# Factorization machine on one core: chunks of twelve tiles in four buffers, TensorE's program as one loop, y on VectorE alone

## Chip, cores, metric

One NeuronCore of a Trainium2 chip. The metric is the device time of one execution in microseconds, taken as the median of several runs.

## The reference

```python
# x: 1024 x 50000 int32 (0 or 1), V: 50000 x 64 float32, bias: 50000 x 1, g_bias: scalar
xf = x.astype(V.dtype)
xv = xf @ V
sum_sq = jnp.sum(xv * xv, axis=-1)
sq_sum = xf @ jnp.sum(V * V, axis=-1)
y = g_bias + xf @ bias + (0.5 * (sum_sq - sq_sum))[:, None]
```

## The kernel before

The host lays x out transposed, still as int32, so that the vocabulary runs over the 128 partitions. A tile is 128 vocabulary rows by 1024 batch columns; there are 391 of them. 48 chunks of 8 tiles (`GROUP`) make up 384, and 7 tail tiles come last, in six pieces (`PIECES`). Each tile is multiplied as eight matmuls, one for each block of 128 batch rows: the block of x is the stationary operand, and the moving one is the tile's row of weights, 198 columns: V split in three bfloat16 parts of 64 columns, each with a column for c = bias - 0.5 * sum(V * V). All products are added up in four PSUM banks (`acc`).

**GpSimd** issues every load of x (L242, the last chunk in two halves at L246, the pieces at L254). These DMAs turn int32 into bfloat16 on the way: a chunk row of 32 KB in memory becomes 16 KB in the partition. Six buffers `x_bf` (`SLOTS`) hold chunks; chunk c is issued once TensorE and VectorE are done with chunk c - 6. The pieces have a buffer of their own, `x_tail`.

**SyncE** issues the loads of V: 16 loads of three chunks each (L199) into two buffers, the tail's V (L202), g_bias (L203), and at the end the store of y (L208).

**VectorE** prepares the weights of chunk c + 2 (`split`, eleven instructions, L306 to L326), and checks each two tiles of x with a running maximum over the raw bits (`check`, L333), so that values over 255 are noticed. Its order is written out by hand: two checks, the split, two checks. In the tail it folds the maximum (L378), checks the last chunk and two pieces in narrow steps (L384), adds up the three parts of each bank (`sum_parts`, L412), reduces squares that ScalarE made (L416), and forms y (L422).

**ScalarE** works in the tail alone: squares of four of the pieces for the same check (L263), squares of the sums and the linear term (L268, L271). A flag is made of all checks (L436, L439), summed over partitions by one matmul (L516) and reduced (L445); each engine then loads it and skips a slower exact path, which these inputs never need.

**TensorE** (L483) is written out for the first six chunks, a loop of six passes over the next, and written out again for the last six. A body waits for the chunk's weights and for the chunk.

The constants at the top and the functions `load_v`, `sub_landed`, `check`, `prepare_ahead`, `finish_y` and `body_products` are what the change touches.

Of the kernel before, what the change touches and what calls it, by code (L numbers as in the profile page):

```python
# [5 lines left out]
ALU = mybir.AluOpType  # L6
# [10 lines left out]
F = 64  # L17
# [13 lines left out]
BODY_SUBS = SLOTS * SUBS  # L31
TILES = -(-VOCAB // P)
CHUNKS = TILES // GROUP
BODIES = CHUNKS // SLOTS
TRIPLES = CHUNKS // TRIPLE
# [4 lines left out]
assert CHUNKS % SLOTS == 0 and SLOTS % W_SLOTS == 0 and SLOTS == 2 * TRIPLE and TRIPLE == W_SLOTS  # L40
# [4 lines left out]
LAST_PARTS = 2  # L45
# [16 lines left out]
HALF_PIECE = [2, 5]  # L62

SQUARED = [0, 1, 4, 5]
# [8 lines left out]
CONSTANTS = W_SLOTS + 7  # L73
# [7 lines left out]
def fm_kernel(nc, x_main, x_lead, x_mid, x_end, v_triples, v_all, g_bias, out):  # L81

    with ExitStack() as ctx:
# [6 lines left out]
        x_bf = [sb(f"x_bf{s}", [P, X_WORDS], BF16) for s in range(SLOTS)]  # L90
        x_tail = sb("x_tail", [P, TAIL * BATCH], BF16)
        v_in = [sb(f"v_in{s}", [P, TRIPLE * V_WORDS], F32) for s in range(V_SLOTS)]
        v_tail = sb("v_tail", [P, TAIL * VB], F32)
# [15 lines left out]
        xv_sq = sb("xv_sq", [P, COLS, F], F32)  # L109
        sum_sq = sb("sum_sq", [P, COLS], F32)  # L110
        linear = sb("linear", [P, COLS], F32)
        g_sb = sb("g_sb", [P, 1], F32)
        y_sb = sb("y_sb", [P, COLS], F32)
        x_wide = sb("x_wide", [P, X_WORDS], I32)
# [13 lines left out]
        last_part_landed = [sem(f"last_part_landed{k}") for k in range(LAST_PARTS)]  # L128
        v_landed = [sem(f"v_landed{s}") for s in range(V_SLOTS)]
        piece_landed = [sem(f"piece_landed{i}") for i in range(len(PIECES))]  # L130
        v_tail_landed = sem("v_tail_landed")
        g_landed = sem("g_landed")
        constants_set = sem("constants_set")
        x_checked = sem("x_checked")
# [3 lines left out]
        w_tail_ready = sem("w_tail_ready")  # L138
        step_summed = sem("step_summed")
        bank_summed = sem("bank_summed")  # L140
# [4 lines left out]
        linear_ready = sem("linear_ready")  # L145
        squares_summed = sem("squares_summed")
        y_ready = sem("y_ready")
        y_stored = sem("y_stored")
        rows_flagged = sem("rows_flagged")
# [20 lines left out]
        def v_of(s):  # L170
            return v_in[s // TRIPLE % V_SLOTS][:, s % TRIPLE * V_WORDS:(s % TRIPLE + 1) * V_WORDS]

        def sub_landed(engine, body, s, k, last):
            if last and s == SLOTS - 1:
                if k % (SUBS // LAST_PARTS) == 0:
                    engine.wait_ge(last_part_landed[k // (SUBS // LAST_PARTS)], 16)
            elif k == 0:
                engine.wait_ge(x_landed[s], (body + 1) * 16)

        def piece_bf(i):  # L180
            t, n, rows, lo, cols, at = PIECES[i]
            return x_tail[0:rows, at:at + n * cols]

# [6 lines left out]

        block = ctx.enter_context(nc.Block())

        @block.sync
        def _(sp):
            def load_v(t):

                if t >= V_SLOTS:
                    sp.wait_ge(w_ready, (t - V_SLOTS + 1) * TRIPLE)
                sp.dma_start(v_in[t % V_SLOTS][:, :], v_triples[t, :, :]).then_inc(v_landed[t % V_SLOTS], 16)  # L199
# [11 lines left out]
            with sp.If(wide > 0):  # L211
                def load_wide(c):
                    sp.dma_start(x_wide[:, 0:X_WORDS], x_main[c, :, 0:X_WORDS]).then_inc(wide_x_landed, 16)
                    sp.dma_start(v_wide[:, :], v_all[c, :, :]).then_inc(wide_v_landed, 16)
# [19 lines left out]
        def _(pool):  # L234

            for c in range(CHUNKS):
                s = c % SLOTS
                if c >= SLOTS:
                    pool.wait_ge(step_summed, (c - SLOTS + 1) * SUBS)
                    pool.wait_ge(x_checked, (c - SLOTS + 1) * SUBS)  # L240
                if c < CHUNKS - 1:
                    pool.dma_start(x_bf[s][:, :], x_main[c, :, :]).then_inc(x_landed[s], 16)  # L242
                else:
                    for k in range(LAST_PARTS):
                        words = slice(k * X_WORDS // LAST_PARTS, (k + 1) * X_WORDS // LAST_PARTS)
                        pool.dma_start(x_bf[s][:, words], x_main[c, :, words]).then_inc(last_part_landed[k], 16)  # L246
            for i, (t, n, rows, lo, cols, at) in enumerate(PIECES):
# [6 lines left out]
                pool.dma_start(piece_bf(i), src).then_inc(piece_landed[i], 16)  # L254

        @block.scalar
        def _(act):
# [8 lines left out]
            def square_bank(k):  # L266
                act.wait_ge(xv_ready, k + 1)
                nc.scalar.activation(bank_of(xv_sq, k), bank_of(xv, k)[:, :, 0:F], ACT.Square).then_inc(squared, 1)  # L268

            def linear_bank(k):  # L270
                nc.scalar.activation(linear[:, 2 * k:2 * k + 2], bank_of(xv, k)[:, :, F],  # L271
                                     ACT.Identity, bias=g_sb[:, :]).then_inc(linear_ready, 1)

            act.wait_ge(constants_set, CONSTANTS)
            act.wait_ge(g_landed, 16)
            sum_squares(0, SQUARED[0])
            sum_squares(1, SQUARED[1])
            for k in (0, 1):
                square_bank(k)
                linear_bank(k)  # L280
            sum_squares(2, SQUARED[2])
            sum_squares(3, SQUARED[3])
            square_bank(2)
            square_bank(3)
            linear_bank(2)
            linear_bank(3)
# [13 lines left out]
        def _(dve):  # L300
# [27 lines left out]
            def check(body, s, k, last):  # L328
                done = body * BODY_SUBS + s * SUBS + k
                sub_landed(dve, body, s, k, last)  # L330
                if not isinstance(done, int) or done > 0:
                    dve.wait_ge(x_checked, done)
                nc.vector.tensor_tensor(top_bits[:, :], top_bits[:, :], x_sub(s, k).bitcast(U16),  # L333
                                        ALU.max).then_inc(x_checked, 1)

            def prepare_ahead(body, s, first, last):
                c = body * SLOTS + s
                ahead = s + AHEAD
                if last and ahead >= SLOTS:
                    return  # L340

                if ahead % TRIPLE == 0:
                    dve.wait_ge(v_landed[ahead // TRIPLE % V_SLOTS], (body + 1 + ahead // SLOTS) * 16)

                if not first or s >= 1:
                    dve.wait_ge(step_summed, c * SUBS)
                split(v_of(ahead % SLOTS), w_bf[ahead % W_SLOTS], GROUP, prep_step, (c + AHEAD) * PREP_STEPS, w_ready)
# [11 lines left out]
            nc.vector.memset(top_bits[:, :], 0).then_inc(constants_set, 1)  # L359
            nc.vector.memset(square_sums[:, :], 0.0).then_inc(constants_set, 1)  # L360
            nc.vector.memset(ones[:, :], 1.0).then_inc(constants_set, 1)
            nc.vector.memset(zeros[:, :], 0.0).then_inc(constants_set, 1)
            nc.vector.memset(term_weights[0:F, :], 0.5).then_inc(constants_set, 1)
            nc.vector.memset(term_weights[F:VB, :], 1.0).then_inc(constants_set, 1)
            dve.wait_ge(constants_set, CONSTANTS)
            dve.wait_ge(v_landed[0], 16)
            for c in range(AHEAD):
                split(v_of(c), w_bf[c], GROUP, prep_step, c * PREP_STEPS, w_ready)
            dve.wait_ge(v_tail_landed, 16)
            split(v_tail[:, :], w_bf_tail, TAIL, tail_prep_step, 0, w_tail_ready)  # L370
            body_steps(0, first=True)
            with dve.Fori(1, BODIES - 1) as body:
# [13 lines left out]
            dve.wait_ge(x_checked, ALL_SUBS - SUBS)  # L386
            fold(BATCH, 1)
            fold(BANK, 2)
            steps = 2
            for k in range(SUBS):  # L390
                sub_landed(dve, BODIES - 1, SLOTS - 1, k, True)
                for j in range(CHUNK * HALVES):
                    op = narrow(x_sub(SLOTS - 1, k)[:, j * BANK:(j + 1) * BANK], P)
                    if j < CHUNK * HALVES - 1:
                        op.then_inc(top_step, 1)
                        steps += 1
                        dve.wait_ge(top_step, steps)
                    else:
                        op.then_inc(x_checked, 1)
                        dve.wait_ge(x_checked, ALL_SUBS - SUBS + k + 1)  # L400

            def check_piece(i):
                n, rows, cols = PIECES[i][1], PIECES[i][2], PIECES[i][4]
                dve.wait_ge(piece_landed[i], 16)
                for j in range(n * cols // BANK):
                    narrow(piece_bf(i)[:, j * BANK:(j + 1) * BANK], rows).then_inc(top_step, 1)
# [180 lines left out]
```

## Time and profile before

| | us |
|---|---|
| median of 3 runs | 518.94 (517.82 to 519.02) |
| the profiled execution, whole time | 518.68 |
| its span, first to last instruction | 516.9 |
| TensorE busy in the span | 343.6 |
| VectorE busy in the span | 431.2 |
| ScalarE, GpSimd busy | 8.7, 29.4 |

An execution takes some 1.8 us more than its span. Busy times are unions of an engine's instructions; idle time of an engine costs something only if it lies on the chain of waits that ends last. The DMA share counts the recorded time of each packet against 16 engines; records of neighbouring packets overlap, so it can pass 100%.

### The profile page before, as it was taken

The numbers are of one execution on the slowest core, as the hardware profiler recorded it, in microseconds if no ns is written. First come the engines' busy times: TensorE is split into PE (matmuls) and PEld (weight loads), VectorE is DVE, ScalarE is ACT, GpSimd is POOL, SyncE is SP. The second block draws the span as 40 slices with busy tenths as digits, with TensorE's granted clock in tenths as the row PEclk, the third lists the DMA queues.
The fourth block names the chain that finished last, engine by engine and source line by source line (L and its number), as shares of the span: only waits on it lengthen the run. The fifth ranks groups of instructions, "written<-read, shape, count | busy, mean of one in ns | idle before, by whom it ended". The sixth has DMA issues, their size and how long they took to land.

```text
span 516.9 us, 7861 instructions
## 1 busy us (share of the span) xinstructions
PE 343.6 (66%) x3129; PEld 320.8 (62%) x3129; DVE 431.2 (83%) x772; ACT 8.7 (2%) x17; POOL 29.4 (6%) x59
## 2 busy tenths in 40 slices
PE   0657675686665856866578656856666586758685
PEld 0556665576665755766577656856656586658584
DVE  8967879699787887978699787987979699789985
ACT  0000000000000000000000000000000000000006
POOL 2000000000000000000000000000000000030000
PEclk9987879787887897788878797887879787888888
DMA  9999999999999999999999999999999999999994
GB/s 217 236 251 209 227 239 221 245 212 228 233 226 239 221 236 218 228 237 221 244 221 222 232 227 238 222 234 218 231 236 219 244 219 223 232 219 223 207 211 79
DMA packets 10573, 115.60 MB, mean 224 GB/s; under 512 B 1440, under 2 KB 1728, under 8 KB 4288
## 3 DMA queue, kind: packets, MB, share of 16 engines
q0 software_dynamic: 7824, 102.40, 93.2%
q1 hardware_dynamic: 2736, 13.02, 6.5%
q8 instruction: 9, 0.15, 0.1%
q14 instruction: 4, 0.03, 0.0%
HBM read 217.81 MB, written 0.00 MB: 421 GB/s over the span
## 4 chain that ended last, share of the span: by engine, by line
PE 61%; another core or an unknown queue 26%; DMA 9%; issue 1%; DVE 1%; POOL 0%; ACT 0%; DVEq 0%; POOLq 0%
PE acc L483 61%; DMA x_bf<-x_main 9%; DVE xv L412 0%; POOL x_bf L242 0%; DVE top_bits L384 0%; DVE sum_sq L416 0%; ACT linear L271 0%; DVE y_sb L422 0%; ACT xv_sq L268 0%; DVE top_of_row L429 0%; DVE wide_count L445 0%; DVEq L421 0%; DVEq L411 0%; POOLq L581 0%
## 5 line engine op out<-in xcount | busy, mean ns | idle before, releaser
L483 PE MATMUL acc<-w_bf,x_bf 128*128 128x198 bf16 x3072 | 338.1, 282 | 167.4 <-DMA x_bf<-x_main 167.4
L483 PEld LDWEIGHTS acc<-w_bf,x_bf 128*128 128x128 bf16 x3072 | 316.1, 112 | 189.3 <-issue 163.3
L333 DVE TENSOR_TENSOR top_bits<-top_bits,x_bf 128x2048 uint16<-128x2048 uint16 x188 | 230.3, 1225 | 73.0 <-DMA x_bf<-x_main 69.7
L242 POOL DMA_DIRECT2D x_bf<-x_main x47 | 25.0, 535 | 417.2 <-DVE top_bits L333 416.4
L311 DVE TENSOR_REDUCE v_sum<-v_sq 128x8 f32<-128x512 f32 (+1 forms) x49 | 33.3, 679 | 0.0
L318 DVE TENSOR_TENSOR w_bf<-v_rest,w_bf 128x512 bf16<-128x512 f32 x48 | 33.2, 692 | 0.0
L309 DVE TENSOR_TENSOR v_rest<-v_in,w_bf 128x512 f32<-128x512 f32 x48 | 32.9, 686 | 0.0
L307 DVE TENSOR_TENSOR v_sq<-v_in 128x512 f32<-128x512 f32 x48 | 32.8, 684 | 0.0
L306 DVE CAST w_bf<-v_in 128x512 bf16<-128x512 f32 x48 | 20.2, 421 | 0.2 <-DMA v_in<-v_triples 0.2
L313 DVE CAST w_bf<-v_rest 128x512 bf16<-128x512 f32 x48 | 20.1, 418 | 0.0
L326 DVE TENSOR_TENSOR w_bf<-c_rest,w_bf 128x8 bf16<-128x8 f32 x48 | 9.4, 196 | 1.7
L324 DVE CAST w_bf<-c_rest 128x8 bf16<-128x8 f32 x48 | 8.9, 185 | 1.6
L263 ACT ACT_TABLE_LOAD x1 | 1.3, 1283 | 505.7 <-DMA x_tail<-x_lead 505.7
L322 DVE TENSOR_TENSOR c_rest<-c_full,w_bf 128x8 f32<-128x8 f32 x48 | 8.3, 173 | 1.7
L320 DVE CAST w_bf<-c_full 128x8 bf16<-128x8 f32 x48 | 8.6, 178 | 0.0
L315 DVE SCALAR_TENSOR_TENSOR c_full<-v_sum,v_in 128x8 f32<-128x8 f32 x48 | 8.0, 167 | 0.0
L384 DVE TENSOR_TENSOR top_bits<-top_bits,x_bf 128x512 uint16<-128x512 uint16 x16 | 6.8, 425 | 0.6
L483 PE MATMUL acc<-w_bf_tail,x_tail 128*128 128x198 bf16 (+1 forms) x56 | 5.3, 248 | 1.4 <-DMA x_tail<-x_mid 1.2
L483 PEld LDWEIGHTS acc<-w_bf_tail,x_tail 128*128 128x128 bf16 (+1 forms) x56 | 4.6, 97 | 2.1 <-DMA x_tail<-x_mid 1.7
L263 ACT ACTIVATE squares_off<-x_tail 128x2048 bf16<-128x2048 bf16 (+2 forms) x4 | 5.5, 1372 | 0.2
L384 DVE TENSOR_TENSOR top_bits<-top_bits,x_tail 128x512 uint16<-128x512 uint16 (+1 forms) x3 | 1.3, 420 | 2.4 <-DMA x_tail<-x_end 2.4
L357 DVE MEMSET w_bf<- 128x792 uint32 x3 | 2.2, 718 | 1.2 <-PEq L581 1.0
(38 smaller groups left out, 19.5 us busy)
## 6 DMA issues: line engine op xcount, KB each, us to landing
x_bf<-x_main POOLq DMA_DIRECT2D x47, 2048.0 KB, 52.6
v_in<-v_triples SPq DMA_DIRECT2D x16, 780.0 KB, 15.6
x_bf<-x_main POOLq DMA_DIRECT2D x2, 1024.0 KB, 45.9
x_tail<-x_lead POOLq DMA_DIRECT2D x1, 512.0 KB, 50.8
x_tail<-x_mid POOLq DMA_DIRECT2D x1, 512.0 KB, 52.7
x_tail<-x_mid POOLq DMA_DIRECT2D x2, 256.0 KB, 53.7
v_tail<-v_all SPq DMA_DIRECT2D x1, 227.5 KB, 5.0
x_tail<-x_end POOLq DMA_DIRECT2D x2, 80.0 KB, 53.3
```

What stands on the lines that cost most here:

```text
L242: pool.dma_start(x_bf[s][:, :], x_main[c, :, :]).then_inc(x_landed[s], 16)
L306: nc.vector.tensor_copy(hi, v[:, :, 0:F]).then_inc(step, 1)
L307: nc.vector.tensor_tensor(sq, v[:, :, 0:F], v[:, :, 0:F], ALU.mult).then_inc(step, 1)
L309: nc.vector.tensor_tensor(rest, v[:, :, 0:F], hi, ALU.subtract).then_inc(step, 1)
L311: nc.vector.reduce_sum(v_sum[:, 0:n], sq, AX_X).then_inc(step, 1)
L313: nc.vector.tensor_copy(mid, rest).then_inc(step, 1)
L318: nc.vector.tensor_tensor(lo, rest, mid, ALU.subtract).then_inc(step, 1)
L320: nc.vector.tensor_copy(c_hi, c_full[:, 0:n]).then_inc(step, 1)
L324: nc.vector.tensor_copy(c_mid, c_rest[:, 0:n]).then_inc(step, 1)
L326: nc.vector.tensor_tensor(c_lo, c_rest[:, 0:n], c_mid, ALU.subtract).then_inc(ready, 1)
L333: nc.vector.tensor_tensor(top_bits[:, :], top_bits[:, :], x_sub(s, k).bitcast(U16), ALU.max).then_inc(x_checked, 1)
L483: mm = nc.tensor.matmul(block_of(q), x[:, n * P:(n + 1) * P], w, start=first and q % 2 == 0, stop=False, skip_group_check=True)
```

## The change

Chunks have twelve tiles (32 of them, the tail is still seven tiles), so that a DMA of x moves 3 MB into the buffers and reads 48 KB per partition in one row. There are four buffers for x and four for weights. V of the first two chunks and of the tail comes in one load, the rest in 15 loads of two chunks. g_bias rides in a spare row of the last piece, as a weight that meets a row of ones in x. VectorE does all six checks of a chunk and then the split; the last chunk is checked like the others, and four of its narrow steps per pair of tiles are gone. TensorE first zeroes the banks with four matmuls and then runs one loop of eight passes over four chunks; in the middle of every chunk it waits for VectorE's fourth check, since that is how it learns that the second part of the last chunk has landed. In the tail ScalarE only squares pieces (five of six, after a small instruction that brings its table load forward), GpSimd turns those sums into flags, and VectorE makes y by a product and one sum over 65 columns for each half.

```diff
-GROUP = 8
+GROUP = 12
 CHUNK = 2
 SUBS = GROUP // CHUNK
-SLOTS = 6
-W_SLOTS = 3
+SLOTS = 4
+W_SLOTS = 4
 AHEAD = 2
-TRIPLE = 3
-V_SLOTS = SLOTS // TRIPLE
+V_GROUP = 2
+V_SLOTS = 2
+BODY = V_GROUP * V_SLOTS
...
-SQUARED = [0, 1, 4, 5]
+SQUARED = [0, 1, 3, 4, 5]
+CHECKED = 2
...
         @block.sync
-            load_v(0)
-            sp.dma_start(v_tail[:, :], v_all[CHUNKS, :, 0:TAIL * VB]).then_inc(v_tail_landed, 16)
-            sp.dma_start(g_sb[:, :], g_bias[:, :]).then_inc(g_landed, 16)
-            for t in range(1, TRIPLES):
-                load_v(t)
+            sp.dma_start(v_first[:, :], v_start[:, :]).then_inc(v_first_landed, 16)
+            for t in range(V_LOADS):
+                first = AHEAD + t * V_GROUP
+                n = min(V_GROUP, CHUNKS - first) * V_WORDS
                 if t >= V_SLOTS:
-                    sp.wait_ge(w_ready, (t - V_SLOTS + 1) * TRIPLE)
+                    sp.wait_ge(w_ready, first - V_GROUP)
+                sp.dma_start(v_in[t % V_SLOTS][:, 0:n], v_groups[t, :, 0:n]).then_inc(v_landed[t % V_SLOTS], 16)
...
         @block.gpsimd
                 if c >= SLOTS:
-                    pool.wait_ge(step_summed, (c - SLOTS + 1) * SUBS)
-                    pool.wait_ge(x_checked, (c - SLOTS + 1) * SUBS)
+                    pool.wait_ge(step_summed, (c - SLOTS + 1) * SUBS + 1)
+                    pool.wait_ge(x_checked, (c - SLOTS + 1) * SUBS + 1)
                 if c < CHUNKS - 1:
                     pool.dma_start(x_bf[s][:, :], x_main[c, :, :]).then_inc(x_landed[s], 16)
...
+            pool.wait_ge(piece_squared, len(SQUARED))
+            nc.gpsimd.tensor_scalar(row_wide[:, 1:], square_sums[:, :], SQUARE_256, None, ALU.is_ge).then_inc(sums_flagged, 1)
...
         @block.scalar
             act.wait_ge(constants_set, CONSTANTS)
-            act.wait_ge(g_landed, 16)
...
+            nc.scalar.activation(act_warm[:, :], ones[:, :], ACT.Square)
+            for i, of in enumerate(SQUARED):
+                sum_squares(i, of)
...
         @block.vector
-            def body_steps(body, first=False, last=False):
-                for s in range(SLOTS - 1 if last else SLOTS):
+            def body_steps(body, last=False):
+                for s in range(BODY):
                     for k in range(SUBS):
                         check(body, s, k, last)
-                        if k == 1:
-                            prepare_ahead(body, s, first, last)
+                    if not last or s + AHEAD < BODY:
+                        prepare_ahead(body, s)
...
+            def finish_y(h):
+                dve.wait_ge(xv_ready, 2 * h + 2)
+                sums = half_of(xv, h)[:, :, 0:F]
+                nc.vector.scalar_tensor_tensor(sums, sums, 0.5, sums, ALU.mult, ALU.mult).then_inc(squared, 1)
+                dve.wait_ge(squared, h + 1)
+                nc.vector.reduce_sum(y_sb[:, h * COLS // HALVES:(h + 1) * COLS // HALVES], half_of(xv, h), AX_X).then_inc(y_ready, 1)
...
         @block.tensor
-            body_products(0, first=True)
-            with pe.Fori(1, BODIES - 1) as body:
-                body_products(body)
-            body_products(BODIES - 1, last=True)
+            pe.wait_ge(constants_set, CONSTANTS)
+            for k in range(COLS // 2):
+                mm = nc.tensor.matmul(acc[:, k, :], zeros[:, 0:P], zeros[:, :], start=True, stop=False, skip_group_check=True)
+            mm.then_inc(step_summed, 1)
+            with pe.Fori(0, CHUNKS // SLOTS) as body:
+                for s in range(SLOTS):
+                    pe.wait_ge(w_ready, body * SLOTS + s + 1)
+                    pe.wait_ge(x_landed[s], (body + 1) * 16)
+                    for k in range(SUBS):
+                        if k == PART_SUBS:
+                            pe.wait_ge(x_checked, (body * SLOTS + s) * SUBS + k + 2)
```

TensorE, the last chunk and the first pieces, before: nothing but landings and weights is waited for (a row alone and the one below it are 64 or 32 matmuls together; the names behind "waits" are semaphores).

```order
L483 MATMUL acc<-w_bf,x_bf 128x198 [waits x_landed4,w_ready]
L483 MATMUL acc<-w_bf,x_bf 128x198 x63
L483 MATMUL acc<-w_bf,x_bf 128x198 [waits last_part_landed0,w_ready]
L483 MATMUL acc<-w_bf,x_bf 128x198 x31
L483 MATMUL acc<-w_bf,x_bf 128x198 [waits last_part_landed1]
L483 MATMUL acc<-w_bf,x_bf 128x198 x31
L483 MATMUL acc<-w_bf_tail,x_tail 128x198 [waits piece_landed0,w_tail_ready]
```

And TensorE at the same place now, the last chunk of a pass of the loop and what follows it:

```order
L439 MATMUL acc<-w_bf,x_all 128x198 [waits x_landed3,w_ready]
L439 MATMUL acc<-w_bf,x_all 128x198 x47
L453 ISA
L439 MATMUL acc<-w_bf,x_all 128x198 [waits x_checked]
L439 MATMUL acc<-w_bf,x_all 128x198 x47
L446 REGISTER_ALU
L446 COMPARE_AND_BRANCH
L439 MATMUL acc<-w_bf_tail,x_tail 128x198 [waits piece_landed0,w_tail_ready]
```

The wait for `last_part_landed1` went, a wait for `x_checked` came in the middle of each chunk, and 48 matmuls instead of 32 stand behind it in the last one.

VectorE's tail, before:

```order
L384 TENSOR_TENSOR top_bits<-top_bits,x_bf 128x512 x16
L384 TENSOR_TENSOR top_bits<-top_bits,x_tail 80x512
L412 TENSOR_REDUCE xv<-acc 128x130 x2
L384 TENSOR_TENSOR top_bits<-top_bits,x_tail 128x512 x2
L429 TENSOR_REDUCE top_of_row<-top_bits 128x1
L416 TENSOR_REDUCE sum_sq<-xv_sq 128x2 x2
L422 SCALAR_TENSOR_TENSOR y_sb<-sum_sq,linear 128x4
L412 TENSOR_REDUCE xv<-acc 128x130 x2
L436 TENSOR_SCALAR row_wide<-top_of_row 128x1
L439 TENSOR_SCALAR row_wide<-square_sums 128x4
L416 TENSOR_REDUCE sum_sq<-xv_sq 128x2 x2
L422 SCALAR_TENSOR_TENSOR y_sb<-sum_sq,linear 128x4
```

And now:

```order
L321 TENSOR_TENSOR top_bits<-top_bits,x_all 128x2048 x12
L364 TENSOR_TENSOR top_bits<-top_bits 128x1024
L364 TENSOR_TENSOR top_bits<-top_bits 128x512
L370 TENSOR_TENSOR top_bits<-top_bits,x_tail 80x512
L390 TENSOR_REDUCE top_of_row<-top_bits 128x1
L374 TENSOR_REDUCE xv<-acc 128x130 x2
L394 TENSOR_SCALAR row_wide<-top_of_row 128x1
L380 SCALAR_TENSOR_TENSOR xv<-xv 128x4x64
L382 TENSOR_REDUCE y_sb<-xv 128x4
L374 TENSOR_REDUCE xv<-acc 128x130 x2
L380 SCALAR_TENSOR_TENSOR xv<-xv 128x4x64
L382 TENSOR_REDUCE y_sb<-xv 128x4
```

Behind the last pair of `TENSOR_REDUCE xv<-acc` there stood four instructions of VectorE with ScalarE's squares between them; now two stand there, and neither waits for another engine.

## Rows read from the trace of the kernel before

**Rows 1.** The page: busy time, DMA share in 40 slices, issue to landing
```profile
PE 343.6 (66%) x3129; PEld 320.8 (62%) x3129; DVE 431.2 (83%) x772; ACT 8.7 (2%) x17; POOL 29.4 (6%) x59
...
DMA  9999999999999999999999999999999999999994
...
x_bf<-x_main POOLq DMA_DIRECT2D x47, 2048.0 KB, 52.6
```
**Rows 2.** Chain in order of time, late chunks: start us, us, what
```profile
463.81 8.29 PE acc L483 x64
...
473.49 5.63 PE acc L483 x64
...
492.87 12.73 PE acc L483 x128
```
**Rows 3.** DMA queues, 456 to 485.06, no V: packets, MB, share of 16 engines
```profile
DMA packets 432, 6.29 MB, mean 217 GB/s; under 512 B 48, under 2 KB 48, under 8 KB 48
...
q0 software_dynamic: 431, 6.28, 101.3%
```
**Rows 4.** DMA queues, 330 to 423, nine chunks with V
```profile
q0 software_dynamic: 1296, 18.87, 95.1%
q1 hardware_dynamic: 432, 2.40, 6.5%
```
**Rows 5.** DMA queues, 0 to 4.7: all that moved before x
```profile
q1 hardware_dynamic: 226, 0.93, 60.2%
```
**Rows 6.** DMA queues, 0 to 144: blocks of instructions
```profile
q8 instruction: 6, 0.10, 0.2%
```
**Rows 7.** Lines L246 (last halves of x) and L254 (pieces): issues, us to landing
```profile
L246 POOL DMA_DIRECT2D x_bf<-x_main x2: 528/532/535, 453.8 to 454.3; - x2
...
DMA to landing us min/median/max: 43.8/45.9/48.1
...
L254 POOL DMA_DIRECT2D x_tail<-x_end x2: 556/567/578, 455.9 to 457.5; - x2
...
DMA to landing us min/median/max: 50.8/53.0/54.1
```
**Rows 8.** Windows of three chunks: us, busy PE PEld DVE ACT POOL, PEclk, DMA, GB/s
```profile
361.00:392.00 31.00, 20.71 (x193) 19.42 (x193) 25.95 (x45) 0.00 (x0) 1.57 (x4) 0.83 1.02 229
```
**Rows 9.** Groups of VectorE: busy us, mean ns | idle before, releaser
```profile
L333 DVE TENSOR_TENSOR top_bits<-top_bits,x_bf 128x2048 uint16<-128x2048 uint16 x188 | 230.3, 1225 | 73.0 <-DMA x_bf<-x_main 69.7
L412 DVE TENSOR_REDUCE xv<-acc 128x130 f32<-128x390 f32 x4 | 2.1, 558 | 0.9 <-PE acc L483 0.9
L416 DVE TENSOR_REDUCE sum_sq<-xv_sq 128x2 f32<-128x128 f32 x4 | 1.0, 279 | 0.1
```
**Rows 10.** Windows of TensorE alone: us, busy (count), granted clock, DMA, GB/s
```profile
454.10:459.80 5.70, 5.62 (x64) 1.00 1.04 221
463.80:472.10 8.30, 8.29 (x64) 0.66 1.04 221
501.00:505.60 4.60, 4.59 (x54) 1.00 1.05 209
```
**Rows 11.** Timeline of the tail: start us, us, engine line op
```profile
505.75 1.28 ACT L263 ACT_TABLE_LOAD   x1 [505.75 <-DMA x_tail<-x_lead]
...
511.08 1.20 PE L483 MATMUL acc<-w_bf_tail,x_tail 128*128 128x198 bf16 x12 [0.35 <-DMA x_tail<-x_mid]
...
511.82 1.04 ACT L263 ACTIVATE squares_off<-x_tail 128x1024 bf16<-128x1024 bf16 x1
...
513.02 1.03 DVE L412 TENSOR_REDUCE xv<-acc 128x130 f32<-128x390 f32 x2
...
513.58 0.19 ACT L263 ACTIVATION_READ_ACCUMULATOR squares_off<-x_tail 80x1 f32 x1
...
514.87 0.16 DVE L422 SCALAR_TENSOR_TENSOR y_sb<-sum_sq,linear 128x4 f32<-128x4 f32 x1 [0.16 <-ACT linear L271]
514.95 0.14 DVE L445 TENSOR_REDUCE wide_count<-count_ps 1x1 int32<-1x5 f32 x1
```

More of the change, by code:

```diff
@@ L71, with fm_kernel @@
 PREP_STEPS = 10
-CONSTANTS = W_SLOTS + 7
+CONSTANTS = W_SLOTS + 6 + 2 * HALVES
 BF16_256 = 0x4380
 SQUARE_256 = 256.0 * 256.0
-def fm_kernel(nc, x_main, x_lead, x_mid, x_end, v_triples, v_all, g_bias, out):
+def fm_kernel(nc, x_main, x_lead, x_mid, x_end, v_start, v_groups, v_all, g_bias, out):
     with ExitStack() as ctx:
@@ L182, in piece_bf, with end_cols @@
             return x_tail[0:rows, at:at + n * cols]
+        def end_cols(h):
+            return slice(HALF_AT[h] + MID * BANK, HALF_AT[h] + (MID + 1) * BANK)
         def bank_parts(k):
@@ L211, in _ @@
             with sp.If(wide > 0):
+                sp.dma_start(g_sb[:, :], g_bias[:, :]).then_inc(g_landed, 16)
                 def load_wide(c):
@@ L328, in check @@
             def check(body, s, k, last):
[L329 to L333, printed above, removed]
-                                        ALU.max).then_inc(x_checked, 1)
[L336 to L347, printed above, removed]
@@ L349, in body_steps @@
-            def body_steps(body, first=False, last=False):
-                for s in range(SLOTS - 1 if last else SLOTS):
+                done = (body * BODY + s) * SUBS + k
+                if k == 0:
+                    dve.wait_ge(x_landed[s % SLOTS], (body * (BODY // SLOTS) + s // SLOTS + 1) * 16)
+                if last and s == BODY - 1 and k == PART_SUBS:
+                    dve.wait_ge(last_part_landed, 16)
+                dve.wait_ge(x_checked, done + 1)
+                nc.vector.tensor_tensor(top_bits[:, :], top_bits[:, :], x_sub(s % SLOTS, k).bitcast(U16),
+                                        ALU.max).then_inc(x_checked, 1)
@@ new lines, in prepare_ahead @@
+            def prepare_ahead(body, s):
+                c = body * BODY + s
+                if s % V_GROUP == 0:
+                    dve.wait_ge(v_landed[s // V_GROUP], (body + 1) * 16)
+                dve.wait_ge(step_summed, c * SUBS + 1)
+                v = v_in[s // V_GROUP][:, s % V_GROUP * V_WORDS:(s % V_GROUP + 1) * V_WORDS]
+                split(v, w_bf[(s + AHEAD) % W_SLOTS], GROUP, prep_step, (c + AHEAD) * PREP_STEPS, w_ready)
+            def body_steps(body, last=False):
+                for s in range(BODY):
@@ L362, in _ @@
             nc.vector.memset(zeros[:, :], 0.0).then_inc(constants_set, 1)
+            for h in range(HALVES):
+                nc.vector.memset(x_tail[64:P, end_cols(h)], 0.0).then_inc(constants_set, 1)
             nc.vector.memset(term_weights[0:F, :], 0.5).then_inc(constants_set, 1)
             nc.vector.memset(term_weights[F:VB, :], 1.0).then_inc(constants_set, 1)
-            dve.wait_ge(constants_set, CONSTANTS)
-            dve.wait_ge(v_landed[0], 16)
+            dve.wait_ge(constants_set, CONSTANTS - HALVES)
+            for h in range(HALVES):
+                nc.vector.memset(x_tail[G_ROW:G_ROW + 1, end_cols(h)], 1.0).then_inc(constants_set, 1)
+            dve.wait_ge(v_first_landed, 16)
             for c in range(AHEAD):
[L368 to L372, printed above, removed]
+                split(v_first[:, c * V_WORDS:(c + 1) * V_WORDS], w_bf[c], GROUP, prep_step, c * PREP_STEPS, w_ready)
+            split(v_first[:, AHEAD * V_WORDS:], w_bf_tail, TAIL, tail_prep_step, 0, w_tail_ready)
+            with dve.Fori(0, BODIES - 1) as body:
                 body_steps(body)
@@ L384, in narrow @@
                 return nc.vector.tensor_tensor(top, top, x.bitcast(U16), ALU.max)
[L386 to L406, printed above, removed]
-                    dve.wait_ge(top_step, steps + j + 1)
-                return steps + n * cols // BANK
             def sum_parts(k):
```

138 lines of the change are left out of this document (52 added, 86 removed).

## Prediction

> **What bounds the kernel now.** Read the busy shares first, then the DMA line, then the chain of waits. VectorE is the busiest engine at 83%, yet the DMA line is at 9 in every slice but the last [rows 1]: the kernel is a stream of x. In the chain, TensorE starts a chunk of 64 matmuls every (492.87 - 463.81) / 3 = 9.69 us and works 5.6 to 8.3 us of that, whatever its clock [rows 2]. The DMA queues of the same stretch say how full the stream is: 101.3% of 16 engines without loads of V [rows 3], 95.1% and 6.5% with them [rows 4]. A chunk reads 4.19 MB in 9.69 us, 433 GB/s. A load of x lands 52.6 us after its issue [rows 1], five chunks' worth: the queue is deep, and when exactly a buffer comes free costs nothing. So the time is the start, the stream, and what follows its last bytes. The last half chunk lands at 454.3 + 48.1 = 502.4 and the last piece at 457.5 + 54 = 511.5 [rows 7]; y is there at 515.03 and the flag at 515.09 [rows 11].
>
> **The stream: fewer packets.** Without V a chunk is 8 data packets and one count per DMA engine, nine in all. The change makes 16 chunk DMAs less, so 16 x 9 = 144 packets less on each engine, for the same bytes. What is a packet's fixed cost? In rows 4 the 1152 data packets of x take 95.1% of 93 us x 16, 1.23 us each (32 KB read); the 384 of V take 0.25 us (6.1 KB read). The line through both has 0.0377 us per KB and 22 ns at zero. But the records add up to 1.3% over the wall time [rows 3], 0.126 us in a chunk, 14 ns for each of its nine packets: so much of the 22 is overlap, and 8 ns are left. The two last halves speak for rather less: the second lands 48.1 + 0.53 - 43.8 = 4.83 us after the first [rows 7], twice that is 9.66, so that nine more packets in a chunk's bytes cannot be seen. I take 6 ns, nearer to the packets than to zero: 144 x 6 ns = **0.9 us** gained (bounds 0 and 144 x 22 ns = 3.2). The Trainium skill has another price, in "DMA: Bandwidth & Descriptors", section "Anatomy of one DMA": about 2.0 us fixed per DMA plus its bytes. By that, if it were paid in series, 16 DMAs less would save 32 us; the shares over 100% show it as latency behind a deep queue.
>
> **The stream: V and g_bias.** Two DMAs less (18 to 16), 18 packets an engine: **0.1 us** (0 to 0.4). Up to 4.7 us no packet of x runs, and V's take 60.2% of 4.7 us = 2.83 us of each engine for 0.93 MB, which at 433 GB/s needs 2.15 [rows 5]. The first load is now larger (8.1 KB a row) and is followed at once by the next, so part of that slack moves V that used to share the stream: I take **0.3 us** (0 to 0.7), since the ramp at the start stays.
>
> **The stream: program code.** Six blocks of 16 KB of instructions go through the DMA engines in the first 144 us [rows 6], while TensorE works through two bodies of six chunks. A block takes 16 x 0.0377 = 0.6 us of one engine, and a chunk lands with the slowest of 16. The one loop of 384 matmuls needs about half of these, and none for a last body. Whether they fall on the slowest engine the rows don't tell: **0.2 us** (0 to 0.6).
>
> Sum: the stream's end comes **1.5 us** earlier (0 to 4.9), the last half at 500.9, the last piece at 510.0.
>
> **The steady part costs nothing.** VectorE is busy 25.95 / 3 = 8.65 us per chunk [rows 8], of which four checks are 4 x 1.225 = 4.9 [rows 9] and the split 3.75. Now: six checks 7.35, a split of at most 1.5 x 3.75 = 5.6, together 13.0 in a period of 1.5 x 31 / 3 = 15.5. At a landing it is free, its fourth check is done 5.0 us later, and TensorE, which waits for it after 48 matmuls (4.2 us at 0.088, 6.2 at the lower clock [rows 10]), loses at most 0.8 us; 48 matmuls wait behind. It is through 12.4 us after a landing at the worst. GpSimd's next load waits for both, with three chunks queued: 46.5 - 12.4 = 34 us of work are left for the DMA engines. That cover would have to shrink by 34 us before the coarser buffers cost anything. SyncE's loads of V wait for weights two chunks ahead of use, and only the store of y stands behind them. The four zeroing matmuls and the longer memsets and first splits (about 6 us more on VectorE) lie under chunk 0's and chunk 1's flight; VectorE catches up by 2.5 us a chunk.
>
> **The tail.** Here the order rows in the section on the change matter. VectorE is idle when the last half lands at 500.9; TensorE must wait for its check, 1.25 us, and a hand-over, so it starts at 502.3. 48 + 56 = 104 matmuls follow, at 5.62 / 64 = 0.088 [rows 10]: 9.1 us, to 511.4. Before, it ended at 511.08 + 1.20 = 512.28 [rows 11], paced by landings; now it is paced by itself, since the last piece is there at 510.0. So of the stream's 1.5 us the wait for the check takes back 0.6. VectorE on the other hand began the last two `sum_parts` 0.74 us late (513.02 against 512.28), behind checks and sums. Now, after bank 1 (20 matmuls earlier, 509.7), two reductions 1.04, a flag 0.15, a product and a sum over 256 and 260 elements, for which I take 0.42 each, between the 0.28 of 128 elements and the 0.56 of 390 [rows 9]: free at about 511.9 with the gaps. Then `sum_parts` twice, 1.03, product and sum 0.84: y at **513.8**, 1.2 before today's 515.03. The flag: ScalarE ended at 513.77 after a table load of 1.28 that now comes early, and squares one piece more, 1.04 + 0.19, but none of the banks [rows 11]; it ends by about 512.6. GpSimd's comparison has no row like it; bounds are 0.1 and 1 us (from a memset-sized instruction to the largest instruction of the tail); I take 0.5, and the matmul and reduction behind it end by 513.8 as well.
>
> Total: **-1.2 us**. The profiled execution took 518.68, which gives 517.5; the median is 0.26 above it, so the forecast is **517.7 us**.
>
> **Rivals.**
>
> *Larger rows pay more (chance 0.14).* If the 22 ns of the records are real and not overlap, the stream gains 3.2 instead of 0.9: 517.7 - 2.3 = 515.4. For it: the intercept in rows 4. Against: shares over 100%, and the halves. The same page, section "Where 436 GB/s comes from", puts the port ceiling at 435.2 GB/s; by that a chunk of 9.69 us could not get below 9.64, so 48 of them could gain 2.4 us in all.
>
> *The stream doesn't get shorter (0.16).* The 48 KB rows may be cut into pieces, so that the change doesn't do what it says, or packets are free and nothing moves at the start. Then 1.5 us go missing, and the new wait for the check stays: 517.7 + 1.5 = 519.2. For it: the halves in rows 7. The packet counts decide.
>
> *TensorE meets the low clock behind the new wait (0.08), the rival on the slow side.* It has 2 us without work before the last half if it was quick with the first. The granted clock falls after idle stretches: the same 64 matmuls took 5.62 us at 1.00 and 8.29 at 0.66 [rows 10], 2.7 more, the lower of 1.2 and 2.4 GHz for part of the way. With that in the tail, where TensorE now paces itself, y comes at 516.5: 520.4 us. It decides once TensorE's last 104 matmuls take over 10.4 us. Against: 454.1 to 459.8 follows a wait for a landing as well and ran at 1.00, and so did 501 to 505.6 in the tail [rows 10].
>
> *The flag is late (0.05).* If GpSimd's comparison takes over 1.8 us, the flag passes 515.1 and the gain is gone: about 519.2.
>
> **How the numbers follow.** About 0.3%, 1.6 us, can be told from no change here. The forecast's case has 0.57 and a range of its own of 516.9 to 518.4 (packets 0.3 to 1.4, start 0 to 0.6, code 0 to 0.5, and some 0.3 of the median's own spread); the line at 517.4 leaves some 0.4 of it on the faster side, 0.23. With all of the first rival that is 0.37. Slower by over 0.3% (above 520.5) needs half of the clock rival and something unseen: 0.07. The rest, 0.56, is within 0.3%. The range, 516.2 to 519.3, takes in the rivals at 519.2 and leaves out most of the first rival and the clock: below 0.2 together.
>
> **What the profile of the changed kernel would show.** Data packets of x: 128 an engine fewer, 24 KB each; a mean rate without V that is higher by under 0.5%. A period of 15.5 us per chunk, TensorE pausing under 1 us in its middle, VectorE busy 13 of 15.5. The last half landing near 500.9 and the last piece near 510.0. TensorE's last matmul near 511.4 with no gap from the last half on, at a granted clock of 1.00; y near 513.8. I am wrong if the last half lands at 502 or later, if TensorE waits in the tail for pieces, or if VectorE or GpSimd ends it.

## The result and the profile after

| | before | changed |
|---|---|---|
| median of 5 runs, us | 518.69 | 515.87 (515.63 to 516.04) |
| profiled execution, its span, us | 518.68, 516.9 | 516.04, 514.2 |
| last half chunk lands | 502.4 | 500.0 |
| y ready | 515.03 | 512.36 |

The ratio is 0.9953, 95% interval 0.9941 to 0.9964. By the medians the changed kernel is 2.8 us faster than the kernel before in the same series of runs (0.54%), where the forecast had 1.2: the way was forecast, but less than half of the size. The median lies 0.3 us under the range that was given. The page of the changed kernel, its DMA part and busy times, against [rows 1]:

```profile
PE 334.1 (65%) x3133; PEld 314.6 (61%) x3133; DVE 419.8 (82%) x584; ACT 8.5 (2%) x12; POOL 23.0 (4%) x44
...
DMA  9999999999999999999999999999999999999994
...
q0 software_dynamic: 5520, 102.40, 92.9%
q1 hardware_dynamic: 2448, 13.02, 6.5%
q8 instruction: 3, 0.05, 0.0%
```

It is the same stream, still at 9 in every slice but the last, in 5520 packets (3968 of them of 24 KB) instead of 7824, with three blocks of code instead of nine. VectorE and TensorE have a little less work, most of it under the stream, where it is worth nothing. The three-chunk windows of [rows 8] are two chunks now, the same 24 tiles:

```profile
361.00:392.00 31.00, 20.78 (x192) 19.63 (x192) 25.17 (x36) 0.00 (x0) 1.05 (x2) 0.83 1.01 229
```

VectorE is busy 12.6 us per chunk (13 were forecast). In three of the 32 chunks TensorE waited for a check, 2.9 us in all, longest in the last chunk:

```profile
PE acc L439 <- DVE top_bits L321: 2.9, 3, 1.7
```

The timeline of the tail (start us, us, engine line op), which answers to [rows 11]:

```profile
500.06 3.74 DVE L321 TENSOR_TENSOR top_bits<-top_bits,x_all 128x2048 uint16<-128x2048 uint16 x3 [3.18 <-DMA x_all<-x_main]
501.34 4.27 PE L439 MATMUL acc<-w_bf,x_all 128*128 128x198 bf16 x48 [1.75 <-DVE top_bits L321]
...
505.45 4.95 PE L439 MATMUL acc<-w_bf_tail,x_tail 128*128 128x198 bf16 x56
...
510.38 0.24 POOL L257 TENSOR_SCALAR row_wide<-square_sums 128x5 bf16<-128x5 f32 x1 [52.47 <-ACT squares_off L266]
510.42 1.02 DVE L374 TENSOR_REDUCE xv<-acc 128x130 f32<-128x390 f32 x2
...
511.48 0.43 DVE L380 SCALAR_TENSOR_TENSOR xv<-xv 128x256 f32<-128x256 f32 x1
511.94 0.42 DVE L382 TENSOR_REDUCE y_sb<-xv 128x4 f32<-128x260 f32 x1
512.28 0.14 DVE L401 TENSOR_REDUCE wide_count<-count_ps 1x1 int32<-1x6 f32 x1
```

The reader sees the forecast's chain: landing, check, 48 and 56 matmuls without a gap, two reductions, product, sum. It stands 1.4 us earlier than forecast. The granted clock over the 104 matmuls was 1.00:

```profile
501.30:510.40 9.10, 9.05 (x104) 1.00 0.68 127
```

So the open questions are two: why the stream was 2.4 us shorter and not 1.5, and what each part of the change is worth. A third came with the first experiment: what ends the program once y is there.

### The profile page after: what moved, and what is told of

It is laid out like the page before. It is cut to its first block, busy times and chain, and to the rows that moved or that the text cites. A ratio compares the mean times of both kernels' runs of the same rounds, so it can differ in the third digit from the quotient of the medians.

```text
span 514.2 us, 7577 instructions
## 1 busy us (share of the span) xinstructions
PE 334.1 (65%) x3133; PEld 314.6 (61%) x3133; DVE 419.8 (82%) x584; ACT 8.5 (2%) x12; POOL 23.0 (4%) x44
## 3 DMA queue, kind: packets, MB, share of 16 engines
q0 software_dynamic: 5520, 102.40, 92.9%
## 4 chain that ended last, share of the span: by engine, by line
PE 56%; another core or an unknown queue 26%; DMA 16%; DVE 1%; issue 1%; POOL 0%; POOLq 0%
PE acc L439 56%; DMA x_all<-x_main 16%; DVE xv L374 0%; DVE top_bits L321 0%; DVE y_sb L382 0%; DVE xv L380 0%; POOL x_all L242 0%; POOL x_all L244 0%; DVE row_wide L394 0%; DVE wide_count L401 0%; POOLq L545 0%
## 5 line engine op out<-in xcount | busy, mean ns | idle before, releaser
L439 PE MATMUL acc<-w_bf,x_all 128*128 128x198 bf16 x3072 | 327.3, 278 | 166.4 <-DMA x_all<-x_main 163.5
L439 PEld LDWEIGHTS acc<-w_bf,x_all 128*128 128x128 bf16 x3072 | 309.3, 110 | 185.1 <-issue 128.6
L321 DVE TENSOR_TENSOR top_bits<-top_bits,x_all 128x2048 uint16<-128x2048 uint16 x192 | 235.2, 1225 | 84.2 <-DMA x_all<-x_main 78.5
L242 POOL DMA_DIRECT2D x_all<-x_main x31 | 18.3, 594 | 418.5 <-PE acc L439 417.7
L297 DVE TENSOR_REDUCE v_sum<-v_sq 128x12 f32<-128x768 f32 (+1 forms) x33 | 30.9, 935 | 0.0
L304 DVE TENSOR_TENSOR w_bf<-v_rest,w_bf 128x768 bf16<-128x768 f32 x32 | 30.7, 959 | 0.0
L295 DVE TENSOR_TENSOR v_rest<-v_in,w_bf 128x768 f32<-128x768 f32 x30 | 28.5, 951 | 0.0
L293 DVE TENSOR_TENSOR v_sq<-v_in 128x768 f32<-128x768 f32 x30 | 28.5, 950 | 0.0
L299 DVE CAST w_bf<-v_rest 128x768 bf16<-128x768 f32 x32 | 17.8, 555 | 0.0
L292 DVE CAST w_bf<-v_in 128x768 bf16<-128x768 f32 x30 | 16.6, 553 | 0.0
```

The costliest lines, as they stand in the source:

```text
L292: nc.vector.tensor_copy(hi, v[:, :, 0:F]).then_inc(step, 1)
L293: nc.vector.tensor_tensor(sq, v[:, :, 0:F], v[:, :, 0:F], ALU.mult).then_inc(step, 1)
L295: nc.vector.tensor_tensor(rest, v[:, :, 0:F], hi, ALU.subtract).then_inc(step, 1)
L297: nc.vector.reduce_sum(v_sum[:, 0:n], sq, AX_X).then_inc(step, 1)
L299: nc.vector.tensor_copy(mid, rest).then_inc(step, 1)
L304: nc.vector.tensor_tensor(lo, rest, mid, ALU.subtract).then_inc(step, 1)
```

## Experiments

All were timed in five rounds beside the kernel before, in three series. Its median was 518.78 us in the series of e1 to e4, 519.02 in that of e5 to e8 and 518.99 in that of e9 to e12 (518.69 in that of the changed kernel), so that 0.2 or 0.3 us between medians of different series mean nothing. Ratios are to the kernel before, with 95% intervals. Unless said otherwise, an edit is to the changed kernel.

### e1: chunks of eight tiles

```diff
-GROUP = 12
-SLOTS = 4
-W_SLOTS = 4
-V_GROUP = 2
+GROUP = 8
+SLOTS = 6
+W_SLOTS = 6
+V_GROUP = 3
```

> The changed kernel with chunks of 8 tiles, six buffers for x and weights and V in loads of three chunks; all else as changed. Theory A (a DMA costs each DMA engine about 3 ns per data packet and 21 ns for its count, some 50 ns in all, read from the even spacing of packets): 16 more DMAs, 0.8 us slower than the changed kernel, 516.7 against 515.9. Theory B (the 22 ns of the records are paid for each of nine packets): 3.2 us slower, 519.1. Theory C (size of the chunks is worth nothing, all of the gain is at the start, in the code and in the tail): within 0.2 us of the changed kernel.

518.45 us, ratio 1.000 (0.998 to 1.002): 2.6 us slower than the changed kernel, so the whole gain seems to hang on twelve tiles. The time alone speaks for theory B (519.1) rather than A (516.7). But the last half landed at 501.30, 1.2 us later than in the changed kernel and not 3.2, and the end of the timeline says more:

```profile
511.64 0.24 POOL L257 TENSOR_SCALAR row_wide<-square_sums 128x5 bf16<-128x5 f32 x1 [57.32 <-ACT squares_off L266]
511.81 0.42 DVE L382 TENSOR_REDUCE y_sb<-xv 128x4 f32<-128x260 f32 x1
...
512.26 0.35 SPq L206 DMA_DIRECT2D out<-y_sb  x1
```

y is there at 512.23, 0.1 us before the changed kernel's, and its span is 516.7. The timeline shows nothing in the last four microseconds. The trace's records of the sequencers, the parts of the engines that issue and wait, do: each engine's program closes with an instruction named DRAIN, and in e1 GpSimd's is the last to end, 0.2 us before the span does. In five of the kernels (start and length of GpSimd's drain, us; the end of the span):

```
kernel                         loads of x  drain from  length   drain ends  span
before                             55        456.8      57.0      513.8     516.9
changed                            39        510.3       3.6      513.9     514.2
e1 (8 tiles)                       55        511.6       4.9      516.5     516.7
e2 (six DMAs a chunk)             199        518.1       8.8      526.9     527.2
e3 (products written out)          39        511.4       3.8      515.2     515.4
```

In the kernel before, GpSimd has nothing to do behind its last DMA and the drain is over under the tail. In the changed one an arithmetic instruction stands at the end of GpSimd's program, at 510.4, and a drain of 3.6 us begins with it; it is over 0.1 us before SyncE is through with y. With 55 loads it takes 4.9 us and ends 2.6 us behind SyncE's (513.9). That it ends the program is so far a reading; e5 and e10 test it.

### e2: every chunk by six DMAs

```diff
-                    pool.dma_start(x_bf[s][:, :], x_main[c, :, :]).then_inc(x_landed[s], 16)
+                    for k in range(SUBS):
+                        words = slice(k * X_WORDS // SUBS, (k + 1) * X_WORDS // SUBS)
+                        pool.dma_start(x_bf[s][:, words], x_main[c, :, words]).then_inc(x_landed[s], 16)
...
-                    pe.wait_ge(x_landed[s], (body + 1) * 16)
+                    pe.wait_ge(x_landed[s], (body + 1) * 16 * SUBS)
```

The first half of the last chunk and VectorE's wait are changed alike.

> The changed kernel with every chunk loaded by six DMAs of two tiles each (8 KB rows read), 160 DMAs more, same bytes, same buffers and waits. Theory A (50 ns per DMA and engine): 7.5 to 8 us slower than the changed kernel, about 523.5. Theory B (22 ns for each of nine packets): 160 x 0.2 = 32 us slower, 548. A fixed 2 us per DMA paid in series would give 320 us more.

528.92 us, ratio 1.0189 (1.0175 to 1.0203), 13.0 us more than the changed kernel, where theory A had expected some 7.6. The last half lands at 507.9 (VectorE's next check starts there) instead of 500.06: 7.8 us for 160 DMAs, **49 ns per DMA of nine packets**. For the stream theory A holds; 22 ns a packet would have been 32 us. The other 5.2 us are the tail's, which the expectation had left out: the drain of 8.8 us, 3.5 past where SyncE is through, and TensorE:

```profile
507.90 3.74 DVE L325 TENSOR_TENSOR top_bits<-top_bits,x_all 128x2048 uint16<-128x2048 uint16 x3 [3.43 <-DMA x_all<-x_main]
509.18 5.91 PE L443 MATMUL acc<-w_bf,x_all 128*128 128x198 bf16 x48 [2.11 <-DVE top_bits L325]
```

48 matmuls took 5.91 us where the changed kernel needed 4.27. TensorE had waited 2.1 us for the landing and the check, and the granted clock from 509 to 518 was 0.81. That is the slow rival of the prediction, in a kernel where it happened: 1.6 us.

### e3 and e11: TensorE's program written out, without and with the drain

```diff
+            def body_products(body):
...
-            with pe.Fori(0, CHUNKS // SLOTS) as body:
+            body_products(0)
+            with pe.Fori(1, CHUNKS // SLOTS - 1) as body:
+                body_products(body)
+            body_products(CHUNKS // SLOTS - 1)
```

> The changed kernel with TensorE's first and last pass written out around a loop of six, as before the change; same instructions, waits and buffers. Theory D (the 0.9 us by which the last half landed earlier than forecast come from fewer blocks of code in the DMA queues): the last half lands 0.7 to 1.0 us later than the changed kernel's 500.04 and the time is 0.9 us longer. Theory E (they come from the loads at the start): within 0.3 us of the changed kernel.

517.28 us, ratio 0.9967 (0.9955 to 0.9979), 1.4 slower than the changed kernel. Theory D named the wrong place: y is at 512.27, no later than in the changed kernel, and TensorE started on the last half at 501.25, 0.1 us earlier. Nine blocks of code instead of three went through the queues before the end, one of them in the tail:

```profile
q0 software_dynamic: 524, 2.01, 99.9%
q8 instruction: 1, 0.02, 0.6%
```

(DMA queues from 495 to 505.) The pieces behind it landed 1 us later, which TensorE did not notice, since it paces itself there; ScalarE did, GpSimd's instruction came at 511.4, and the drain of 3.8 us from there ended the program at 515.2.

e11 is the same with the flags of the squares on VectorE:

```diff
-            pool.wait_ge(piece_squared, len(SQUARED))
-            nc.gpsimd.tensor_scalar(row_wide[:, 1:], square_sums[:, :], SQUARE_256, None, ALU.is_ge).then_inc(sums_flagged, 1)
...
             sum_parts(3)
+            dve.wait_ge(piece_squared, len(SQUARED))
+            nc.vector.tensor_scalar(row_wide[:, 1:], square_sums[:, :], SQUARE_256, None,
+                                    ALU.is_ge).then_inc(sums_flagged, 1)
             finish_y(1)
```

> TensorE's products written out as in e3, flags on VectorE. In e3 the last half landed no later and y came at 512.27, but the pieces came 1 us late behind a block of code at 500, ScalarE ended 1 us later and GpSimd's drain after it. Theory F: with the drain gone the written-out program costs nothing, 515.9 to 516.3. Theory D (code in the DMA queues costs by itself): stays near e3's 517.3.

515.89 us, ratio 0.9940 (0.9927 to 0.9954). With the drain out of the way, the written-out program costs this kernel nothing.

### e5 and e6: eight and twelve tiles, flags on VectorE

The edit of e11, on e1 and on the changed kernel.

> Chunks of 8 tiles as in e1, and the flags of the squares made on VectorE instead of GpSimd. In e1 y was there at 512.23, as early as in the changed kernel (512.36), but the span ended 4.5 us later instead of 1.8; the trace has a closing drain of GpSimd's queue of 4.9 us behind its one arithmetic instruction. Theory F (the drain behind that instruction ends the program): without it the span ends 2 us after y, the time falls from 518.5 to 516.2. Theory G (something else in 55 instead of 38 loads of x ends late, for example the other engines): stays within 0.5 us of 518.5.

> The changed kernel with the flags of the squares made on VectorE. Theory F: GpSimd's drain of 3.6 us ends 0.1 us before SyncE is through with y, so that moving it is worth nothing, and VectorE's added 0.16 us costs 0.1: 515.9 to 516.1. Theory G: the same; this run and e5 together tell whether chunks of 12 gain by the stream (then e5 and e6 differ) or only by the drain (then they are equal within 0.2).

516.07 us (0.9943, 0.9930 to 0.9956) and 515.92 us (0.9942, 0.9929 to 0.9955). Moving one small instruction off GpSimd is worth 2.4 us with eight tiles and nothing with twelve, as theory F has it, and the two are now equal within 0.15 us. The trace tells why. VectorE's first check of the last half, in e5 and then in e6:

```profile
501.15 2.49 DVE L318 TENSOR_TENSOR top_bits<-top_bits,x_all 128x2048 uint16<-128x2048 uint16 x2 [2.09 <-DMA x_all<-x_main]
```

```profile
499.94 3.74 DVE L318 TENSOR_TENSOR top_bits<-top_bits,x_all 128x2048 uint16<-128x2048 uint16 x3 [3.17 <-DMA x_all<-x_main]
```

Twelve tiles bring the half 1.2 us earlier. But it is a half of six tiles instead of four, with 48 matmuls behind the check instead of 32: from this line to y it takes 11.3 us in e5 (512.40) and 12.3 in e6 (512.24). What the stream gives, the larger last half takes back.

### e4, e7, e9: the loads at the start

e4 loads V of two chunks, V of the tail and g_bias apart; e7 adds the load of g_bias alone:

```diff
             sp.dma_start(v_first[:, :], v_start[:, :]).then_inc(v_first_landed, 16)
+            sp.dma_start(g_sb[:, :], g_bias[:, :]).then_inc(g_landed, 16)
```

> The changed kernel with V of the first two chunks, V of the tail and g_bias as three loads at the start, g_bias unused afterwards, as the kernel before had them. Theory D: within 0.3 us of the changed kernel. Theory E: the last half lands 0.7 to 1.5 us later and the time is longer by as much.

> The changed kernel with the load of g_bias (128 rows of 4 bytes) behind the first load of V, nothing else. Theory H (the 8 tiny packets an engine slow the packets of x behind them, 1.83 to some 1.95 us each in e4): 0.8 to 0.9 us slower than the changed kernel, the same loss as in e4. Theory I (the loss of e4 is the separate load of the tail's V, or an earlier start of x): within 0.2 us of the changed kernel.

e4: 517.01 us (0.9961, 0.9947 to 0.9974), y at 513.14. e7: 517.69 us (0.9977, 0.9966 to 0.9988). VectorE's first check of the last half, in e4 and then in e7:

```profile
500.84 3.75 DVE L323 TENSOR_TENSOR top_bits<-top_bits,x_all 128x2048 uint16<-128x2048 uint16 x3 [3.18 <-DMA x_all<-x_main]
```

```profile
501.61 3.75 DVE L320 TENSOR_TENSOR top_bits<-top_bits,x_all 128x2048 uint16<-128x2048 uint16 x3 [3.15 <-DMA x_all<-x_main]
```

In e4 the half is 0.8 us later than in the changed kernel and the median 1.1 longer, as theory E had it. In e7, where the load of g_bias is all that was added, they are 1.55 and 1.8: twice what theory H had. So the load of g_bias costs the stream time by itself, but how much hangs on what stands around it: e4 has the same load and loses half as much. In e7 131 packets under 512 bytes ran between 5 and 9 us, in e4 36; whether it is this crowding that costs wasn't tested. e9 takes it out of the kernel before; the load of the bias is left out, a zero stands for it:

```diff
-            sp.dma_start(g_sb[:, :], g_bias[:, :]).then_inc(g_landed, 16)
...
+            nc.vector.memset(g_sb[:, :], 0.0).then_inc(constants_set, 1)
...
-            act.wait_ge(g_landed, 16)
```

> The kernel before without the load of g_bias: a memset of zero takes its place, so the load of the bias is left out. Theory H (8 tiny packets on each DMA engine cost the stream 0.9 to 1.2 us at the start, in e4 and e7): 0.9 to 1.5 us faster than the kernel before, with y at 513.5 to 514.2. Theory J (tiny packets cost only where other packets of the start differ): within 0.3 us of the kernel before.

518.18 us against 518.99 in its series, ratio 0.9985 (0.9976 to 0.9994), y at 514.27: 0.8 us faster, a little under what was expected. The DMA queues from 6 to 22 us show the loss. The kernel before:

```profile
DMA packets 409, 3.48 MB, mean 218 GB/s; under 512 B 158, under 2 KB 158, under 8 KB 220
...
q0 software_dynamic: 205, 3.10, 93.5%
q1 hardware_dynamic: 204, 0.39, 7.0%
```

and e9:

```profile
DMA packets 345, 3.87 MB, mean 242 GB/s; under 512 B 32, under 2 KB 32, under 8 KB 156
...
q0 software_dynamic: 205, 3.10, 90.6%
q1 hardware_dynamic: 140, 0.77, 12.2%
```

The same 205 packets of x started in both, but 0.38 MB less of V ran beside them: at 433 GB/s (read bytes, as V is not converted) that is 0.88 us of stream lost. The packets under 512 bytes are 158 against 32: nearly all of the difference is g_bias, 128 rows of 4 bytes. "DMA: Bandwidth & Descriptors", section "Specifications", of the Trainium skill has 512 bytes as the least size for full rate; the trace agrees that these packets cost far more than their bytes: an estimate from the 0.88 us is 0.1 us for each of the 8 of an engine.

### e10: the kernel before, with its flags on GpSimd

```diff
-            dve.wait_ge(piece_squared, len(SQUARED))
-            nc.vector.tensor_scalar(row_wide[:, 1:], square_sums[:, :], SQUARE_256, None,
-                                    ALU.is_ge).then_inc(rows_flagged, 1)
...
+            pool.wait_ge(constants_set, CONSTANTS)
+            pool.wait_ge(piece_squared, len(SQUARED))
+            nc.gpsimd.tensor_scalar(row_wide[:, 1:], square_sums[:, :], SQUARE_256, None,
+                                    ALU.is_ge).then_inc(rows_flagged, 1)
```

> The kernel before with the flags of the squares made on GpSimd. Theory F (a drain of some 4.9 us, as with 55 loads in e1, behind GpSimd's last instruction, ScalarE being through at 513.77): the span ends near 514.0 + 4.9 + 0.2 = 519.1 instead of 516.9, the time is 2.0 to 2.5 us longer. If GpSimd's drain matters only in the changed kernels: within 0.3 us.

520.81 us against 518.99, ratio 1.0037 (1.0023 to 1.0051), 1.8 us slower (2.0 to 2.5 were expected), though y is as early as ever:

```profile
513.88 0.22 POOL L257 TENSOR_SCALAR row_wide<-square_sums 128x4 bf16<-128x4 f32 x1 [55.71 <-ACT squares_off L267]
...
514.80 0.16 DVE L426 SCALAR_TENSOR_TENSOR y_sb<-sum_sq,linear 128x4 f32<-128x4 f32 x1 [0.16 <-ACT linear L275]
```

The drain ran from 513.84 for 4.85 us, to 518.7, and the span was 518.9: theory F, in the other kernel.

### e8 and e12: the half handed over before it is checked

```diff
                 if last and s == BODY - 1 and k == PART_SUBS:
                     dve.wait_ge(last_part_landed, 16)
+                if k == PART_SUBS:
+                    nc.vector.memset(half_mark[:, :], 0.0).then_inc(half_there, 1)
...
-                            pe.wait_ge(x_checked, (body * SLOTS + s) * SUBS + k + 2)
+                            pe.wait_ge(half_there, body * SLOTS + s + 1)
```

e8 has the flags on VectorE besides, e12 leaves them on GpSimd.

> The changed kernel with flags on VectorE, and in the middle of each chunk a memset of one column on VectorE ahead of the fourth check, whose semaphore TensorE waits for instead of the check. If the wait for the check sits on the path of the end, as the sum has it: TensorE starts on the last half 0.2 instead of 1.3 us after its landing, y comes 1.0 to 1.1 us earlier, 514.9. If pieces or VectorE set the end: under 0.5 us gained.

> As e8, but with the flags of the squares on GpSimd as in the changed kernel. Theory F: y comes 0.8 us earlier as in e8, but the drain of 3.6 us from ScalarE's end at 510.3 stays and ends the span at 514.1, so that the gain is not seen: 515.7 to 515.9. If the drain is not on the path here: 515.1 as e8.

e8: 515.21 us against 519.02, ratio 0.9933 (0.9919 to 0.9947), 0.7 us under e6 of the same series and the lowest median here. But its six executions took 514.77 to 516.57 us, two of them longer than any of e6 (515.92 to 516.23), and the intervals of the two ratios overlap: that it is the fastest isn't certain. In the profiled execution y comes at 511.48, 0.76 us earlier than in e6, not the 1.0 to 1.1 expected:

```profile
496.79 7.94 PE L443 MATMUL acc<-w_bf,x_all 128*128 128x198 bf16 x91
...
500.01 0.06 DVE L320 MEMSET half_mark<- 128x1 f32 x1
...
504.56 4.95 PE L443 MATMUL acc<-w_bf_tail,x_tail 128*128 128x198 bf16 x56
```

TensorE was still at the first half when the second was there, and from then on had no gap: its own work is the limit. e12: 516.18 us (0.9944, 0.9930 to 0.9956), where theory F had 515.7 to 515.9. y came at 511.14, the earliest of all, and the span still ended at 514.3, with GpSimd's drain of 3.8 us from 510.2 to 514.1: nothing is gained, as that theory said.

## Why the prediction was right, and where not

The chain of waits was right up to y, but several of its sizes were off. Of the 1.5 us that the forecast lacked, the stream has 0.9 (2.4 instead of 1.5) and the tail 0.6 (0.3 gained instead of 0.3 lost). Of the stream's 2.4 us the runs show 1.2 for twelve tiles and 0.8 for g_bias; 0.4 stay open.

- **The bound.** Right in that the time is the start, the stream and what follows its last bytes; e5 and e6, e8 and the landings agree. What follows y was missing from it (see the flag).
- **Fewer packets, 0.9 us.** About right. e2 measured 49 ns per DMA of nine packets, 5.4 ns a packet where 6 was taken, so 16 DMAs are 0.8 us. From eight to twelve tiles the last half came 1.2 us earlier in e6 than in e5, with one load of V fewer; what it gained beyond e2's price wasn't taken apart.
- **V and g_bias, 0.1 + 0.3 us.** This is the term of the stream that was mis-sized. It counted g_bias as nine packets like others. Taking the load out of the kernel before is worth 0.8 us (e9), twice the whole term. In the changed kernel the load would cost 0.8 us at the last half with the loads of V apart (e4) and 1.55 without (e7). The slack before x starts, 0.3 us of this term, was not tested by itself.
- **Program code, 0.2 us.** In the changed kernel six blocks more change neither the landing of the last half nor the time (e11 against e6). What e3 lost went through pieces, ScalarE and the drain. But the kernel before has such a block behind its last half too, which the term didn't place. Its DMA queues from 500 to 504:

```profile
q0 software_dynamic: 206, 0.80, 99.7%
q8 instruction: 1, 0.02, 1.5%
```

By the packets' records the last of x was there 8.8 us after the last half in the kernel before and 9.1 in e3, but 7.9 in the changed kernel and in e1. The changed TensorE doesn't notice; the one before waited for pieces ([rows 11]). So this block may have cost the kernel before up to 0.8 us of its tail; no run tests it.

- **The steady part, nothing.** Right: VectorE 12.6 us of 15.5 per chunk, the DMA line at 9 to the last slice but one, and 1.2 us of waits for the check in all before the last chunk's.
- **The tail, 0.3 us lost.** The mechanism was right: TensorE waits 1.3 us for the check, runs 104 matmuls in 9.05 us (9.1) at a clock of 1.00, and the last piece doesn't matter (it was there at 508.0, where 510.0 was forecast; in the kernel before it came at 511.1 to 511.2, not 511.5). Mis-sized was VectorE behind it: y came 1.96 us after TensorE's last matmul and not 2.4, since the first half's sums were out of the way 0.1 us after it. In the end the tail gained 0.3 us (12.3 from landing to y; before 12.6). What each of its parts is worth, ScalarE's earlier table load and VectorE's shorter end among them, no run takes apart.
- **The flag.** Right that it doesn't hold up y (GpSimd's instruction took 0.24 us). Wrong that this was all GpSimd could do to the end: its drain was no step of the sum and no rival. In the changed kernel it hides behind SyncE by 0.1 us, so the time came out as if it were not there. That is luck of the sizes: with 55 loads it costs 2.4 us (e1 against e5).
- **The rivals.** The measured 515.87 lies nearer to the 515.4 of the larger rows than to the forecast's 517.7, but not for that rival's reason. The slow one (low clock) came true in e2 and not here. Larger rows paying 3.2 us, or 2 us per DMA in series, is excluded by e2 and by the 1.2 us between e5 and e6. That the stream gets no shorter is excluded by the landings.

What twelve tiles are worth depends on what stands behind them. With the flags on VectorE it is 0.15 us, less than these runs can tell; with the flags on GpSimd it is 2.6. With the flags on VectorE, then, the load of g_bias, 0.8 us in the kernel before, is the largest single part of the gain that a run here shows. The parts don't simply add up: each is worth what the end of the kernel lets through.

## What to carry to other kernels

When a transfer-bound kernel with a full queue changes by a few microseconds, measure three places apart: how early the last bytes land, how long the last result takes from there, and what ends the program behind it. Tiny rows (4 bytes by 128) in front of a full stream can cost as much (0.8 us by e9) as 16 fewer large DMAs gain (0.8 us by e2); put such a value into a row that is loaded anyway. An engine that feeds software DMAs should get no late arithmetic, unless its drain is shown to hide behind the output.

## What the runs showed of the hardware that was not expected

- GpSimd's closing drain began with its last instruction and took 3.6 to 3.8 us after 39 loads, 4.8 to 4.9 after 55 and 8.8 after 199, even though the last packet of x had ended 2.3 to 2.7 us before it began (508.0 and 510.3 in the changed kernel). When no instruction stands behind the last DMA, it starts there and is over 1.9 to 2.6 us after the last packet of x, under the tail. What it does in that time wasn't looked into, and between 39, 55 and 199 loads the chunks differed too.
- A packet of 4 bytes at the start of the stream cost some 0.1 us of its engine (e9, e4) or 0.2 (e7), an estimate from the stream's loss over eight packets, against 5.4 ns for each further packet of e2.
- Why g_bias alone costs the changed kernel (e7) twice what it costs the kernel before (e9), or the changed kernel with V's loads apart (e4), stays open.
